# One of eight experts computed densely beside the shared one, two chunks in each routed unit's slot on TensorE

### Which function is being tuned?

```python
h = layernorm(x) * (1 + ca) + sa            # x: 2 x 2048 x 128, S = 4096 tokens
x = x + ga * causal_mean(h)                 # per sequence
h = layernorm(x) * (1 + cb) + sb
scores = softmax(h @ gate_weight.T).T       # 8 experts x 4096 tokens
vals, idx = top_k(scores.reshape(-1), 8192) # the best 8192 pairs of (expert, token)
gate[expert, token] = vals at those pairs, else 0
y_e = gelu(h @ W1[e] + b1[e]) @ W2[e] + b2[e]          # 128 -> 512 -> 128
ffn = sum_e gate[e] * y_e + (gelu(h @ Ws1 + bs1) @ Ws2 + bs2)
out = x + gb * ffn
```

### Which lines change?

The last expert (`DE = 7`) no longer has units: its weights are loaded once (`WD`), and it is computed for all tokens in the way of the shared one, its result multiplied by the gate of the token (`GD`, zero where the token isn't chosen). The dense work is thus 64 chunks instead of 32: 36 in the front, which the first unit now follows, and 28 in the units' slots 0 to 13, two in each. Blocks 0 to 3 are stored before the first scatter as before; for blocks 4 to 7 x is stored early, and the dense result is added later by a transfer that accumulates in DRAM (`add_block`), issued by GpSimd after slots 3, 7, 11 and 14, with a wait for its landing. GpSimd now also waits for a unit's scatter to land within the unit's own slot, after two gathers. Eight instead of nine units are listed and gathered ahead.

```diff
+DE = E - 1
+NU = 2 * NB + DE - 1
-AHEAD = 9
+AHEAD = 8
-UMIN = TOPK // BLK
+UMIN = (TOPK - S) // BLK
+ND = 2 * NC * NB
+FRONT = 36
+HR = 4
+KEEP = 8
+NSTEP = FRONT + LAG
+NSLOT = NU + 1
+CLOSE_IN = {2 * i: KEEP + i for i in range(NSUM - KEEP)}
+ADD_AFTER = {3: 4, 7: 5, 11: 6, 14: 7}
 def gathered(v):
-    return min(max(NT * AHEAD + PER_GAP * (v + 1), NT * (v + 5)), NT * NU)
+    return min(max(NT * AHEAD + PER_GAP * (v + 1), NT * (v + 4)), NT * NU)
+def dense_in(v, i):
+    n = FRONT + 2 * v + i
+    return n if n < ND else None
...
 # TensorE, units
+            xt(0)
+            for v in range(NSLOT):
+                d0, d1 = dense_in(v, 0), dense_in(v, 1)
+                if v in CLOSE_IN:
+                    close(CLOSE_IN[v])
+                if v < NU:
+                    with when(eng, v, used):
+                        up(v, 0)
+                if d0 is not None:
+                    up_dense(d0)
+                if v:
+                    yt(v - 1)
+                if v < NU:
+                    with when(eng, v, used):
+                        up(v, 1)
+                        down(v, 0)
+                if d0 is not None:
+                    down_dense(d0)
+                if v < NU:
+                    with when(eng, v, used):
+                        up(v, 2)
+                        down(v, 1)
+                if v + AHEAD < NU:
+                    idx_mm(v + AHEAD)
+                if d1 is not None:
+                    up_dense(d1)
+                if v < NU:
+                    with when(eng, v, used):
+                        up(v, 3)
+                        down(v, 2)
+                if v + 1 < NU:
+                    xt(v + 1)
+                if d1 is not None:
+                    down_dense(d1)
+                if v < NU:
+                    with when(eng, v, used):
+                        down(v, 3)
...
 # VectorE: the dense sums; odd ones are the expert's, times its gate
+            def close(m):
+                b = m // 2
+                bank = RB[1] if m < KEEP else YB[1]
...
+                if m % 2:
+                    for t in range(NT):
+                        j = b * NT + t
+                        o = X2[:, b, t * P:(t + 1) * P]
+                        i = eng.scalar_tensor_tensor(o, bank[:, t * P:(t + 1) * P], GD[:, j:j + 1], o, ALU.mult, ALU.add)
...
 # GpSimd
             def scatter(v):
                     eng.wait_ge(M["v_yo"], v + 1)
-                    if v:
-                        eng.wait_ge(M[f"st_sc{(v - 1) % 2}"], 64 * ((v - 1) // 2 + 1))
...
+            def landed(v):
+                with when(eng, v, used):
+                    eng.wait_ge(M[f"st_sc{v % 2}"], 64 * (v // 2 + 1))
+            def add_block(i, b):
+                eng.wait_ge(M["v_cl"], 2 * b + 2)
+                eng.dma_start(out=out[b * BLK:(b + 1) * BLK, :].rearrange("(t p) c -> p t c", p=P),
+                              in_=X2[:, b, :].rearrange("p (t c) -> p t c", t=NT),
+                              accum_op=ALU.add).then_inc(M["st_acc"], 16)
             for v in range(NU):
                 scatter(v)
-                for q in range(gathered(v - 1), gathered(v)):
+                half = min(gathered(v - 1) + PER_GAP, gathered(v))
+                for q in range(gathered(v - 1), half):
                     gather(q // NT, q % NT)
+                landed(v)
+                if v in ADD_AFTER:
+                    add_block(added, ADD_AFTER[v])
+                    added += 1
+                for q in range(half, gathered(v)):
+                    gather(q // NT, q % NT)
+                if v in ADD_AFTER:
+                    eng.wait_ge(M["st_acc"], 16 * added)
```

More of the change, by code:

```diff
@@ L59, in gathered, with up_bank, sum_bank @@
 def gathered(v):
-    return min(max(NT * AHEAD + PER_GAP * (v + 1), NT * (v + 5)), NT * NU)
-SEMS = """ld_cst ld_uc ld_rows ld_x0 ld_x1 ld_x2 ld_x3 ld_x4 ld_x5 ld_x6 ld_x7 ld_wmod ld_ws ld_inv
+    return min(max(NT * AHEAD + PER_GAP * (v + 1), NT * (v + 4)), NT * NU)
+def dense_in(v, i):
+    n = FRONT + 2 * v + i
+    return n if n < ND else None
+def up_bank(n):
+    return n % 2 if n < FRONT else 0
+def sum_bank(m):
+    return m % 2 if m < KEEP else 1
+SEMS = """ld_cst ld_uc ld_rows ld_x0 ld_x1 ld_x2 ld_x3 ld_x4 ld_x5 ld_x6 ld_x7 ld_wmod ld_ws ld_wd ld_inv
 ld_wu0 ld_wu1 ld_wu2 ld_wu3 ld_xg0 ld_xg1 ld_xg2 ld_xg3 ld_xg4 ld_xg5 ld_xg6 ld_xg7 ld_xg8 ld_xg9
-st_gb st_z st_ht0 st_ht1 st_sc st_out0 st_out1 st_sc0 st_sc1
-pe_cols pe_mod pe_gbc pe_t1 pe_t2 pe_t3 pe_t4 pe_t6 pe_lg pe_up pe_dn pe_out pe_sum pe_tie pe_cum pe_dq
+st_gb st_z st_x2 st_ht0 st_ht1 st_sc st_out st_acc st_sc0 st_sc1
+pe_cols pe_mod pe_gbc pe_t1 pe_t2 pe_t3 pe_t4 pe_t6 pe_lg pe_upd pe_dnd pe_up pe_dn pe_out pe_sum pe_tie pe_cum pe_dq
 pe_idx pe_xt pe_yt pe_stc
-a_sil a_gbc a_xn a_x2 a_xn2 a_h2f a_ht a_exp a_gelu a_sh a_dq a_xh a_ye
-v_cols v_mod v_gbd v_st v_ag1 v_ag2 v_xn v_xn2 v_ct v_mt v_x2 v_sub v_sc v_tk v_cnt v_cand v_mask v_tie v_sel v_out
+a_sil a_gbc a_xn a_x2 a_xn2 a_h2f a_ht a_exp a_geld a_gelu a_sh a_dq a_xh a_ye
+v_cols v_mod v_gbd v_st v_ag1 v_ag2 v_xn v_xn2 v_ct v_mt v_x2 v_sub v_sc v_tk v_cnt v_cand v_mask v_tie v_sel v_cl v_gd
 v_ds v_dq v_stc v_eid v_oh v_used v_hm v_idx v_ix v_gread v_cb1 v_cb2 v_gt v_yo v_zero
@@ L114, in adaln_moe @@
         WS = sb("WS", [P, 2 * F])
+        WD = sb("WD", [P, 2 * F])
         WMOD = sb("WMOD", [P, 6 * D])
@@ L135, in adaln_moe @@
         HT = sb("HT", [P, 2, BLK])
-        HF = sb("HF", [P, RING, BLK])
+        HD = sb("HD", [P, HR, BLK])
+        HF = sb("HF", [P, NC, BLK])
         TMP = sb("TMP", [P, TR, BLK])
-        SHO = sb("SHO", [P, 2, BLK])
         XT = sb("XT", [P, 2, BLK])
@@ L142, in adaln_moe @@
         GBC = sb("GBC", [P, 2, D])
+        GD = sb("GD", [P, NB * NT])
+        GDB = sb("GDB", [P, 2])
         SM = sb("SM", [P, 48])
@@ L201, in when, with dense_weights @@
             return eng.If(used > v) if v >= UMIN else ExitStack()
[L203 to L206, removed]
+        def dense_weights(n):
+            return WD if n // NC % 2 else WS
         def sync(eng):
@@ L243, in sync @@
                           ws2.rearrange("(c p) d -> p c d", p=P)).then_inc(M["ld_ws"], 16)
+            eng.dma_start(WD[:, 0:F], w1[DE, :, :]).then_inc(M["ld_wd"], 16)
+            eng.dma_start(WD[:, F:2 * F].rearrange("p (c d) -> p c d", c=NC),
+                          w2[DE, :, :].rearrange("(c p) d -> p c d", p=P)).then_inc(M["ld_wd"], 16)
             eng.wait_ge(M["g_zero"], 1)
@@ L256, in sync @@
                               HT[:, b % 2, :].rearrange("p (t c) -> p t c", t=NT)).then_inc(M[f"st_ht{b % 2}"], 16)
+                if b >= KEEP // 2:
+                    eng.wait_ge(M["a_x2"], b + 1)
+                    eng.dma_start(out[b * BLK:(b + 1) * BLK, :].rearrange("(t p) c -> p t c", p=P),
+                                  X2[:, b, :].rearrange("p (t c) -> p t c", t=NT)).then_inc(M["st_x2"], 16)
             eng.wait_ge(M["v_sc"], 2)
@@ L260, in sync @@
             for s in range(NSTEP):
-                if s in CLOSE_AT:
-                    b = CLOSE_AT[s]
-                    eng.wait_ge(M["v_out"], b + 1)
+                if s in CLOSE_AT and CLOSE_AT[s] % 2:
+                    b = CLOSE_AT[s] // 2
+                    eng.wait_ge(M["v_cl"], 2 * b + 2)
                     eng.dma_start(out[b * BLK:(b + 1) * BLK, :].rearrange("(t p) c -> p t c", p=P),
-                                  SHO[:, b % 2, :].rearrange("p (t c) -> p t c",
-                                                             t=NT)).then_inc(M[f"st_out{b % 2}"], 16)
+                                  X2[:, b, :].rearrange("p (t c) -> p t c", t=NT)).then_inc(M["st_out"], 16)
                 if s in LOAD_AT:
                     load_unit(LOAD_AT[s])
[L269 to L274, removed]
+            eng.wait_ge(M["v_used"], 1)
+            used = eng.value_load(USED[0:1, 0:1], min_val=DE, max_val=NU)
+            for v in range(1, NU - WR + 1):
+                load_unit(v + WR - 1)
         def scalar(eng):
@@ L355, in scalar, with gelu_dense, finish, gelu @@
             expo(1)
[L357 to L373, removed]
-                               scale=GBV[:, n:n + 1]).then_inc(M["a_sh"], 1)
+            def gelu_dense(n):
+                col = (DE if n // NC % 2 else E) * NC + n % NC
+                eng.wait_ge(M["pe_upd"], n + 1)
+                if n >= HR:
+                    eng.wait_ge(M["pe_dnd"], n - HR + 1)
+                eng.activation(HD[:, n % HR, :], UB[up_bank(n)][:, :], ACT.Gelu_apprx_tanh,
+                               bias=B1[:, col:col + 1]).then_inc(M["a_geld"], 1)
+            def finish(m):
+                n = m // 2 // 4
+                bias = (GDB if m % 2 else GBS)[:, n:n + 1]
+                eng.wait_ge(M["pe_dnd"], NC * (m + 1))
+                if m >= TR:
+                    eng.wait_ge(M["pe_out"], m - TR + 1)
+                eng.activation(TMP[:, m % TR, :], YB[sum_bank(m)][:, :], ACT.Identity, bias=bias,
```

(243 more changed lines are left out.)

44 lines of the change are left out of this document (18 added, 26 removed).

### What did one profiled run look like?

The page is one execution under the profiler, slowest core; times in us unless marked ns, Lnnn a source line. Parts: engine busy times, 40 slices in busy tenths (PEclk is TensorE's granted clock), DMA queues, the critical chain, the costliest instruction groups (busy, mean ns, idle before and its releaser), DMA issues.

```text
span 360.1 us, 4615 instructions
## 1 busy us (share of the span) xinstructions
PE 278.1 (77%) x1020; PEld 144.8 (40%) x1020; DVE 169.1 (47%) x798; ACT 136.6 (38%) x224; POOL 210.4 (58%) x218
## 2 busy tenths in 40 slices
PE   0759778899998999998998888899966876785000
PEld 0648667333333554444443444444423333342000
DVE  1899993567788777734444544442121101201100
ACT  1246877434333333443344334444423423241000
POOL 2444633000002777768788788888887787766660
PEclk9999985599999999999999999999989988999555
DMA  7917321004002498665455565565565544433320
GB/s 217 322 50 195 99 59 31 0 29 73 3 1 70 135 269 232 172 193 90 89 108 97 99 117 112 111 108 107 110 114 134 102 68 76 76 32 34 31 23 6
DMA packets 49884, 35.95 MB, mean 100 GB/s; under 512 B 7815, under 2 KB 44478, under 8 KB 49854
## 3 DMA queue, kind: packets, MB, share of 16 engines
q0 software_dynamic: 13824, 14.46, 24.4%
q1 hardware_dynamic: 35792, 20.73, 20.3%
q10 hardware_dynamic: 238, 0.42, 0.5%
HBM read 23.65 MB, written 11.94 MB: 99 GB/s over the span
## 4 chain that ended last, share of the span: by engine, by line
POOL 42%; issue 20%; PE 13%; DMA 4%; DVE 2%; POOLq 1%
POOL out_dram L844 27%; POOL R L831 14%; PE U L962 6%; PE Y L987 4%; DMA out_dram<-YO,IDXB 4%; PE LG L993 1%; PE Y L916 1%; PE R L867 1%; DVE R L463 0%; POOLq L201 0%; POOL RS L796 0%; DVE GJ L695 0%; PE R L1026 0%; DVE TK L622 0%; DVE TK L599 0%
## 5 line engine op out<-in xcount | busy, mean ns | idle before, releaser
L844 POOL DMA_INDIRECT out_dram<-YO,IDXB x72 | 113.4, 1575 | 30.5 <-issue 20.6
L831 POOL DMA_INDIRECT R<-rows_scratch,IDXB x72 | 69.9, 971 | 78.0 <-DVE IDXB L712 56.7
L365 ACT ACTIVATE HF<-U,CB 128x512 f32<-128x512 f32 x72 | 49.5, 687 | 77.1 <-PE U L968 74.1
L968 PE MATMUL U<-XT,XW 128*128 128x512 f32 x144 | 76.5, 613 | 0.7 <-issue 0.7
L987 PE MATMUL Y<-HF,XW 128*128 128x512 f32 x144 | 75.9, 612 | 0.0
L746 DVE SCALAR_TENSOR_TENSOR YO<-R1b,GT,R 128x128 f32<-128x128 f32 x72 | 20.3, 344 | 91.6 <-PE R1b L867 84.6
L987 PEld LDWEIGHTS Y<-HF,XW 128*128 128x128 f32 x144 | 27.4, 196 | 30.8 <-issue 30.8
L968 PEld LDWEIGHTS U<-XT,XW 128*128 128x128 f32 x144 | 26.5, 196 | 26.8 <-issue 26.5
L962 PE MATMUL U<-H2F,WS 128*128 128x512 f32 x64 | 36.6, 659 | 0.0
L365 ACT ACTIVATE HF<-U,COL 128x512 f32<-128x512 f32 x32 | 22.0, 688 | 38.1 <-PE U L962 38.0
L987 PE MATMUL Y<-HF,WS 128*128 128x512 f32 x64 | 34.7, 624 | 0.0
(11 more groups left out here) (144 smaller groups left out, 336.7 us busy)
## 6 DMA issues: line engine op xcount, KB each, us to landing
XW<-in_L_ffn_W_dram SPq DMA_DIRECT2D x36, 256.0 KB, 3.1
XW<-in_L_attn_x_dram SPq DMA_DIRECT2D x8, 256.0 KB, 6.9
rows_scratch<-GBC SPq DMA_DIRECT2D x2, 1024.0 KB, 7.9
rows_scratch<-HT SPq DMA_DIRECT2D x8, 256.0 KB, 2.4
out_dram<-SHO SPq DMA_DIRECT2D x8, 256.0 KB, 3.2
R<-rows_scratch,IDXB POOLq DMA_INDIRECT x72, 2.9
out_dram<-YO,IDXB POOLq DMA_INDIRECT x72, 3.4
INV<-in_inv_dram SPq DMA_DIRECT2D x4, 256.0 KB, 6.3
```

The lines of the kernel that those rows point to most:

```text
L365: eng.activation(HF[:, g % RING, :], UB[g % 2][:, :], ACT.Gelu_apprx_tanh, bias=bias).then_inc(M["a_gelu"], 1)
L831: eng.indirect_dma_start(XG[:, v % XR, s, :], None, rows_dram, bass.IndirectOffsetOnAxis(ap=IDXB[:, v, s:s + 1], axis=0)).then_inc(M[f"ld_ ...
L844: eng.indirect_dma_start(out, bass.IndirectOffsetOnAxis(ap=IDXB[:, v, s:s + 1], axis=0), YO[:, v % 2, s, :], None, compute_op=ALU.add).the ...
L968: eng.matmul(bank[:, :], WU[:, v % WR, c * P:(c + 1) * P], XT[:, v % 2, :], start=True, stop=True).then_inc(M["pe_up"], 1)
```

### What were the times without the change?

| | |
|---|---|
| median of 3 runs | 362.05 us (361.4 to 363.44) |
| profiled execution | 361.9 us, span 360.1 us |
| TensorE busy | 278.1 us (77%) |
| GpSimd busy | 210.4 us (58%) |
| VectorE busy | 169.1 us (47%) |
| ScalarE busy | 136.6 us (38%) |
| scatters `out_dram<-YO,IDXB` | 72, 1575 ns each, 3.4 us from issue to landing |
| gathers `R<-rows_scratch,IDXB` | 72, 971 ns each, 2.9 us from issue to landing |
| chain of waits that ended last | GpSimd 42%, issue 20%, TensorE 13%, DMA 4% |

### What was predicted before the run?

The prediction took GpSimd to pace the kernel before and TensorE to become the pace: -4 us for the slots, +5 for the last transfer, +8 for the start, about 9 more than 362, so 370 us, 357 to 379 in 8 of 10 cases.

### Did it help?

Slower: a run takes 5.3% more time than it did.

The changed kernel takes 381.03 us, median of 10 runs (380.01 to 382.62), against 361.85 us before (360.1 to 363.44, 10 runs): a ratio of 1.0532, with an interval of 1.0507 to 1.0557. It is slower by 19.2 us. The profiled execution has a span of 380.1 us, 20.0 more than before.

The account below looks back on a forecast made before the run.

Parts of the forecast that it names:

- Two units gone, 16 left: In the steady part: the removed expert most likely had two of the 18 units, about 20 us less on GpSimd.
- A slot of 12.2 us on TensorE, which sets the pace of the first thirteen: Units' slots: two dense chunks each make TensorE the pace; 178 us between first and last scatter, where it was 181.6.
- The first scatter 8 to 9 us later, near 170 us: Start of the units: the front's remaining products come first, so the first unit starts near 154 instead of 142 us.
- Three of the four transfers fit into GpSimd's slack of 2 us a slot, and the last costs 5 us: GpSimd's slots: three accumulating transfers are hidden; the last stands between the last two scatters, an estimated 5 us.
- The end as before: From the last unit's first scatter to the end: no term in the forecast's sum, 0 us said.
- the stretch of units: First to last unit's scatter: -4 us for the slots and +5 for the last transfer, +1 us said.

### Why was the prediction right on the side and too small in size?

The main cause, in one sentence: the change takes two units, worth 18.3 us, off GpSimd and gives it four accumulating transfers that cost it about the same, while the dense chunks make TensorE, which had little left, the pace of the units up to 256 us; so the time saved is never seen, and a start 9.3 us later comes on top. With the dense products in the slots shrunk to 2 of 512 columns the kernel took 370.2 us, with the four transfers left out 369.1 us, with both 351.8 us, against 381.0 us for the change and 362 us before. The 18.3 us are read with both loads gone: from the first unit's first scatter to the last unit's it is then 163.3 us, where it was 181.6. The price of the transfers is 370.2 less 351.8, 18.4 us. Neither load alone explains it, and only without both do two units fewer make the kernel faster.

- **Two units gone, 16 left.** Right: 64 scatters instead of 72. It was a guess at the routing, and it came out.
- **A slot of 12.2 us on TensorE, which sets the pace of the first thirteen.** The slot is right: two slots from 203.59 to 227.65 us, 12.03 us each, with TensorE busy 19.99 of 20 us, all at a granted clock of 1.00. The sum was sound, since it used the distance of product starts (0.86 us), not the 1.02 us that one is shown to last. The exchange behind it: 32 more chunks are 32 x 1.72 = 55 us of products, two units fewer only 2 x 8 x 0.86 = 13.8. That TensorE sets the pace held to 256.06 us, seven slots and not thirteen: from there the chain that ended last lies on GpSimd.
- **The first scatter 8 to 9 us later, near 170 us.** Right in size: 170.99, 9.3 us later. The reason given, that the front's remaining products come before the first unit, holds. Of it the products of the four chunks moved into the front are about 4.0 us: with them shrunk the first scatter came at 167.01 us and the last unit's 4.1 us earlier too, though the median of the times fell by 2.5 only. That the rest comes from units that no longer overlap the end of the front follows from the program's order; no run tried it.
- **Three of the four transfers fit into GpSimd's slack of 2 us a slot, and the last costs 5 us.** This is the step that failed. With all four left out, the stretch from the first scatter to the last unit's was 177.3 us instead of 189.6, so they cost 12.3 us where 5 were said: 2.8 us in the first ten intervals and 9.5 us in the last five. Each stands between its neighbours for 5.3 to 5.7 us (217.87 to 223.14, 265.89 to 271.18, 316.28 to 321.86, 354.89 to 360.61 us), and slack made up for most of that only at the first two. For I had taken 10.1 us for a unit on GpSimd throughout, and that is a unit with two gathers. Late units have four, and before the change too two of their scatters were 12.65 us apart:

```profile
276.38 1.62 POOL L844 DMA_INDIRECT out_dram<-YO,IDXB  x1 [0.30 <-issue]
...
289.03 1.61 POOL L844 DMA_INDIRECT out_dram<-YO,IDXB  x1 [0.30 <-issue]
```

  With the transfers left out such a late interval is 12.6 to 12.9 us; in the changed kernel, where no transfer falls into it, it is 13.1 to 13.6 us (292.49 to 306.07, 321.86 to 334.95), of which up to 1.2 us is the wait for the scatter's landing. All of that is more than TensorE's slot of 12.0, so there was no slack for the third transfer: its interval (306.07 to 321.86) took 15.8 us, where it is 12.9 with the transfers left out. The fourth, in a slot without gathers, stood free as foretold. The time of the kernel before had shown it: 17 intervals of 10.13 us would be 172.2 us, not the 181.6 measured. From 292.49 us to the last unit's scatter it took 68.1 us; by the prediction's terms, three slots of 12.2, two of 9.6 and one transfer of 5, it would have been 60.8. That is 7.3 us of the miss.
- **The end as before.** Not in the sum, and 2.6 us off: from the last unit's first scatter to the end 19.5 us, where it was 16.9; in all four kernels tried beside the change it was 19.4 to 19.8, with and without the transfers. After the last landing GpSimd's program still has the branches of six unit slots that don't run, and they now stand behind a wait for landing rather than before it. That this is the cause was not tried.

So the prediction had the slot on TensorE and the start, and missed that GpSimd, with the transfers between its scatters, is the pace again from 256 us on: +8, +1 and 0 us were said for the start, the stretch of units and the tail; +9.3, +8.0 and +2.6 were measured.

Why the transfers stand in GpSimd's way: every scatter adds into the same output, so in this program each transfer waits for the scatter before it and holds the one behind it. The Trainium skill, page "DMA: Bandwidth & Descriptors", section "Rules for kernel authors", says the same as a rule: an accumulating transfer is issued from GpSimd, and beside another access of the same bytes it has to wait for the earlier one's semaphore, or an addition is lost. The trace agrees as to where they sit, all four on GpSimd's queue with 13.5 us of waiting for them; no run here left the wait out.

### What carries over to other kernels?

When work moves from the bound engine to one that is nearly full, compare the two engines slot by slot, over the whole stretch: here GpSimd's 10.13 us against TensorE's 9.59 left TensorE half a microsecond, and it was given 3.4 of products. Take an engine's slot from each part of the stretch, since a late slot with more gathers can be 2.5 us longer than the steady one; slack found in the middle is not there at the end. And price a new transfer on an ordered queue by how long it stands between its neighbours (5.3 to 5.7 us here), not by the time of its instruction (1.4 us).

### What did the runs show of the hardware?

How long one block of 256 KB takes from issue to landing, by queue, in the changed kernel:

```profile
out_dram<-X SPq DMA_DIRECT2D x8, 256.0 KB, 2.8
...
out_dram<-X POOLq DMA_DIRECT2D x4, 256.0 KB, 4.8
```

The same kind of block from the same buffer lands in 2.8 us as a plain store issued by SyncE and in 4.8 us as an accumulating transfer issued by GpSimd. The Trainium skill, page "DMA: Bandwidth & Descriptors", section "Anatomy of one DMA — SWDGE (gpsimd) path", has a fit of 2.0 us plus the bytes over 436e3 per us, which gives 2.6 us as an estimate; for the accumulating transfer the measured 4.8 us decide. Shrinking a float32 product from 512 to 2 columns saved most of its time but not all: the slots' products are then shown to last 0.28 us a pair instead of 1.02, and the one behind starts 0.14 us after it (204.60 and 204.74 us) instead of 0.86.
